# Storing the patch table in long runs, by two turns a tile, in an attention block with deformable convolution

**Profile.** One profiled execution on the slowest core, in us unless ns is written; L12 is line 12 of the kernel. 1 busy time (PEld: TensorE's weight loads), 2 busy tenths in 40 slices (PEclk: granted clock), 3 DMA queues, 4 the chain that ended last, 5 costly groups with the idle time before them and its releaser, 6 DMA issues.

```text
span 348.2 us, 4842 instructions; the slowest of 8 cores (343.5 to 348.2 us)
## 1 busy us (share of the span) xinstructions
PE 256.8 (74%) x1488; PEld 210.7 (61%) x1488; DVE 269.7 (77%) x577; ACT 187.7 (54%) x470; POOL 179.0 (51%) x183
## 2 busy tenths in 40 slices
PE   2969999999999999999999399841121743146727
PEld 1558988999889998889998365331111421124526
DVE  0679999899998999989998547579995666685824
ACT  1458799876988677878887431010222322232443
POOL 4354356432474232234442103888888888888720
PEclk9999999999999999999999889955555675558867
DMA  7392010000100001000000085656555566566730
GB/s 187 121 310 89 2 36 0 1 2 2 36 0 2 0 4 34 2 0 2 1 3 0 0 209 129 194 157 188 166 161 171 173 177 197 173 171 196 220 98 23
DMA packets 14441, 31.64 MB, mean 91 GB/s; under 512 B 1838, under 2 KB 7696, under 8 KB 14416
## 3 DMA queue, kind: packets, MB, share of 16 engines
q0 software_dynamic: 6480, 21.24, 20.9%
q1 hardware_dynamic: 7936, 10.10, 10.5%
HBM read 27.02 MB, written 3.13 MB: 87 GB/s over the span
## 4 chain that ended last, share of the span: by engine, by line
PE 43%; POOL 24%; issue 9%; DVE 8%; ACT 5%; DMA 5%; SPq 2%; another core or an unknown queue 2%; POOLq 0%; ACTq 0%; DVEq 0%
POOL patch L1233 24%; PE ps L533 15%; PE ps L474 9%; PE ps L466 9%; SPq L384 2%; PE ps L640 2%; DMA x_own<-in_x 2%; DVE e_lo L971 2%; PE ps L416 2%; PE ps L403 2%; DVE nmax L953 2%; PE ps L418 1%; DMA patch_table<-stage 1%; PE ps L417 1%
## 5 line engine op out<-in xcount | busy, mean ns | idle before, releaser
L1233 POOL DMA_INDIRECT patch<-patch_table,idx x81 | 97.9, 1208 | 36.4 <-issue 21.6
L1189 POOL TENSOR_SCALAR a_sb<-e_sb,rden 128x640 f32<-128x640 f32 x72 | 57.7, 802 | 93.3 <-DVE rden L961 93.2
L763 ACT ACTIVATE e_hi<-ps 128x256 fp32r<-128x256 f32 (+1 forms) x144 | 60.3, 438 | 24.8 <-PE ps L474 21.3
L971 DVE TENSOR_TENSOR e_lo<-ps,e_hi 128x256 fp32r<-128x256 f32 (+1 forms) x144 | 65.7, 482 | 6.4 <-ACT e_hi L763 4.5
L474 PE MATMUL ps<-w,a_sb 128*128 128x128 f32 x360 | 67.3, 274 | 0.5 <-DVE e_lo L971 0.4
L631 PE MATMUL ps<-w,samp 128*128 128x128 f32 x81 | 22.0, 398 | 58.7 <-DVE samp L1156 56.3
L1143 DVE TENSOR_TENSOR patch<-patch,wts 128x512 f32<-128x512 f32 (+2 forms) x29 | 39.2, 1351 | 25.9 <-DMA patch<-patch_table,idx 25.7
L751 ACT ACTIVATE e_sb<-ps,nmax 128x576 f32<-128x576 f32 x72 | 53.2, 739 | 5.5 <-DVE nmax L953 5.3
L466 PE MATMUL ps<-phi,theta 128*128 128x288 f32 x288 | 52.9, 306 | 3.0 <-DMA phi<-phi 1.8
L953 DVE TENSOR_REDUCE nmax<-ps 128x1 f32<-128x576 f32 x72 | 53.7, 748 | 1.6 <-PE ps L466 1.0
L631 PEld LDWEIGHTS ps<-w,samp 128*128 128x128 f32 x81 | 13.8, 198 | 67.9 <-DVE samp L1156 61.8
(11 more groups left out here) (99 smaller groups left out, 363.0 us busy)
## 6 DMA issues: line engine op xcount, KB each, us to landing
x_rest<-in_x SPq DMA_DIRECT2D x6, 576.0 KB, 7.2
patch<-patch_table,idx POOLq DMA_INDIRECT x81
phi<-phi SPq DMA_DIRECT2D x4, 288.0 KB, 3.0
patch_table<-stage SPq DMA_DIRECT2D x6, 192.0 KB, 4.3
patch_table<-stage SPq DMA_DIRECT2D x4, 256.0 KB, 4.6
x_own<-in_x SPq DMA_DIRECT2D x1, 576.0 KB, 8.0
wd<-in_w_conv SPq DMA_DIRECT2D x1, 576.0 KB, 7.8
x_own<-in_x SPq DMA_DIRECT2D x1, 384.0 KB, 6.2
```

Source lines behind the costliest of these rows:

```text
L763: act.activation(e_hi[:, u % 2, k0:k1, span], ps[:, turned_bank(n, part), 0:(k1 - k0) * CH].rearrange("p (k n) -> p k n", n=CH), ACT.Copy) ...
L971: dve.tensor_tensor(e_lo[:, u % 2, k0:k1, span], ps[:, turned_bank(n, part), 0:(k1 - k0) * CH].rearrange("p (k n) -> p k n", n=CH), e_hi[: ...
L1189: pool.tensor_scalar(a_sb[:, n % 4, :].rearrange("p (h m) -> p h m", h=2), with_twin(e_sb[:, n % 4, :]), rden[:, n % 4:n % 4 + 1], 0.0, AL ...
L1233: pool.indirect_dma_start(patch[:, n % NCH, k].rearrange("p j o -> p (j o)"), None, patches, bass.IndirectOffsetOnAxis(ap=idx[:, n * KK + ...
```

**Timings so far.**

- time, median of 3 runs: 349.19 us (347.86 to 351.41)
- the profiled execution: 350.04 us
- its span on the slowest core: 348.2 us
- span of the other cores: 343.5 to 347.6 us
- busy PE, DVE, ACT, POOL: 256.8, 269.7, 187.7, 179.0 us
- last matmul of the attention to first gather: about 193.9 to 213.6 us
- the gathers, first to last issue: 213.6 to 332.1 us

**Task.**

```python
def reference(x, ...):                       # x: 4 x 128 x 48 x 48
    # layer 0: non-local block
    g_x, phi_x = maxpool2x2(conv1x1(x, Wg, bg)), maxpool2x2(conv1x1(x, Wp, bp))
    theta_x = conv1x1(x, Wt, bt)
    a = softmax(einsum('bcn,bcm->bnm', theta_x, phi_x))
    y = einsum('bnm,bcm->bcn', a, g_x)
    x = batchnorm_train(conv1x1(y, Ww, bw)) + x      # statistics over all four images
    # layer 1: modulated deformable 3x3 convolution
    om = conv3x3(x, w_off, b_off)                    # 18 offsets and 9 masks a pixel
    cols = bilinear_gather(x, grid + offsets) * sigmoid(om[:, 18:])
    out = einsum('bckhw,ock->bohw', cols, w) + b
    return relu(batchnorm_running(out))
```

**Patch.** A stage tile now has two halves for each table row: the turned pixels and, from a second turn of `xp` shifted by one image row, the pixels below them. Within a group the columns are dealt to the turns in strides, so that each partition holds neighbouring table rows, and one store per group writes 2 to 4 KB a partition in one run. ScalarE copies the first half of every group and VectorE the second. Seven multiplications into an unused bank follow the last one of the attention. The pieces of rows end one image row later. GpSimd's affine waits for two residuals. The first offset piece is computed beside groups 2 to 4 in place of 3 to 5.

```diff
-ROW_ENDS = [min(H + 1, -(-end * CH // PW)) for end in TABLE_ENDS]
+ROW_ENDS = [min(H + 1, -(-(end * CH + PW) // PW)) for end in TABLE_ENDS]
-        stage = sb("stage", [CH, TT, C])
+        stage = sb("stage", [CH, TT, 2, C])
-        TAB_BANK = (0, 1, 2, 3, 0, 1)
+        TAB_BANK = ((0, 1), (2, 3))
+        def tab_bank(g, below):
+            return TAB_BANK[g % 2][below]
@@ sync
-            sp.dma_start(table[0:PW, 0:C], zeros[:, :]).then_inc(gaps_stored, 16)
-            sp.dma_start(table[TT * CH:TROWS, C:2 * C], zeros[:, :]).then_inc(gaps_stored, 16)
+            sp.dma_start(table[0:PW, :], zeros[:, :]).then_inc(gaps_stored, 16)
-                sp.wait_ge(*tab_copied_of(g))
-                for j, row in ((0, PW), (1, 0)):
-                    sp.dma_start(table[row + t0 * CH:row + t1 * CH, j * C:(j + 1) * C]
-                                 .rearrange("(q p) e -> p q e", p=CH), stage[:, t0:t1]).then_inc(tab_stored[g], 16)
+                for below in range(2):
+                    sp.wait_ge(tab_copied[below], g + 1)
+                sp.dma_start(table[PW + t0 * CH:PW + t1 * CH, :].rearrange("(p q) e -> p (q e)", p=CH),
+                             stage[:, t0:t1].rearrange("p q j e -> p (q j e)")).then_inc(tab_stored[g], 16)
@@ tensor
+                for _ in range(count):
+                    pe.matmul(side(UN), ident, x_own[:, 0:UN], start=True, stop=True)
+            stay_warm(7)
-                for h in range(g):
-                    if TAB_BANK[h] == TAB_BANK[g]:
-                        pe.wait_ge(*tab_copied_of(h))
-                for t in range(t0, t1):
-                    tr = pe.transpose(ps[:, TAB_BANK[g], (t - t0) * C:(t - t0 + 1) * C], xp[:, t * CH:(t + 1) * CH], ident)
-                tr.then_inc(tab_done, 1)
+                for below in range(2):
+                    if g >= 2:
+                        pe.wait_ge(tab_copied[below], g - 1)
+                    at = t0 * CH + below * PW
+                    columns = xp[:, at:at + (t1 - t0) * CH].rearrange("p (n q) -> p q n", q=t1 - t0)
+                    for q in range(t1 - t0):
+                        tr = pe.transpose(ps[:, tab_bank(g, below), q * C:(q + 1) * C], columns[:, q, :], ident)
+                    tr.then_inc(tab_done, 1)
-            beside = range(3, 6)
+            beside = range(2, 5)
@@ scalar
-                act.wait_ge(tab_done, g + 1)
+                act.wait_ge(tab_done, 2 * g + 1)
...
-                if g == 2:
-                    copy_table(0)
-            for g in range(2, NGRP, 2):
+                if g >= 2:
+                    copy_table(g - 2)
+            for g in range(NGRP - 3, NGRP):
                 copy_table(g)
@@ vector
-                dve.wait_ge(tab_done, g + 1)
+                dve.wait_ge(tab_done, 2 * g + 2)
...
-                if g == 2:
-                    copy_table(1)
-            for g in range(3, NGRP, 2):
+                if g >= 2:
+                    copy_table(g - 2)
+            for g in range(NGRP - 3, NGRP):
                 copy_table(g)
@@ gpsimd
             pool.wait_ge(bn_step, BN0_STEPS)
+            pool.wait_ge(x1_ready, 2)
```

More of the change, by code:

```diff
@@ L137, in deformable_nonlocal @@
         bn1 = sb("bn1", [C, 2])
-        zeros = sb("zeros", [PW, C])
+        zeros = sb("zeros", [PW, 2 * C])
         unused = sb("unused", [C, 3])
@@ L306, in table_tiles @@
             return ((0,) + TABLE_ENDS)[g:g + 2]
-        def tab_copied_of(g):
-            return tab_copied[g % 2], g // 2 + 1
+        def tab_bank(g, below):
+            return TAB_BANK[g % 2][below]
         def set_of(n):
@@ L568, in _, with stay_warm @@
             weigh(UNITS - 1, 0, len(TERMS), NCH - 1)
+            def stay_warm(count):
+                for _ in range(count):
+                    pe.matmul(side(UN), ident, x_own[:, 0:UN], start=True, stop=True)
+            stay_warm(7)
             def table_group(g):
@@ L613, in turn_offsets @@
                 pe.wait_ge(om_ready, PIECE_OF_SET[i])
-                for h in range(NGRP):
-                    if TAB_BANK[h] == OMT_BANK[i]:
-                        pe.wait_ge(*tab_copied_of(h))
+                for below in range(2):
+                    for g in range(2):
+                        if tab_bank(g, below) == OMT_BANK[i]:
+                            pe.wait_ge(tab_copied[below], NGRP)
                 for c in range(c0, c1):
@@ L806, in copy_table @@
                 t0, t1 = table_tiles(g)
-                act.wait_ge(tab_done, g + 1)
-                act.activation(stage[:, t0:t1, :], ps[:, TAB_BANK[g], 0:(t1 - t0) * C].rearrange("p (q e) -> p q e", e=C),
-                               ACT.Copy).then_inc(tab_copied[0], 1)
+                act.wait_ge(tab_done, 2 * g + 1)
+                act.activation(stage[:, t0:t1, 0, :], ps[:, tab_bank(g, 0), 0:(t1 - t0) * C]
+                               .rearrange("p (q e) -> p q e", e=C), ACT.Copy).then_inc(tab_copied[0], 1)
             def copy_offsets(i):
@@ L1047, in copy_table @@
                 t0, t1 = table_tiles(g)
-                dve.wait_ge(tab_done, g + 1)
-                dve.tensor_copy(stage[:, t0:t1, :], ps[:, TAB_BANK[g], 0:(t1 - t0) * C].rearrange("p (q e) -> p q e", e=C))\
-                    .then_inc(tab_copied[1], 1)
+                dve.wait_ge(tab_done, 2 * g + 2)
+                dve.tensor_copy(stage[:, t0:t1, 1, :], ps[:, tab_bank(g, 1), 0:(t1 - t0) * C]
+                                .rearrange("p (q e) -> p q e", e=C)).then_inc(tab_copied[1], 1)
             def mask_halo(row, side, col):
@@ L1224, in _ @@
             patches = table[:, :].rearrange("r (e i) -> (r e) i", i=1)
-            pool.wait_ge(gaps_stored, 2 * 16)
+            pool.wait_ge(gaps_stored, 16)
             for g in range(NGRP):
-                pool.wait_ge(tab_stored[g], 2 * 16)
+                pool.wait_ge(tab_stored[g], 16)
             for j, (n, i, k0, k1) in enumerate(TAP_GROUPS):
```

**Predicted.** The prediction took the patch table's stores to bound the start of the gathers. Long-run stores and faster turns bring the first gather 3.7 us sooner, so 349.2 - 3.7 = 345.5 us, range 343.5 to 347.8.

**Outcome.** Faster: a run takes 0.59% less time than it did.

| | before | after |
|---|---|---|
| time, median of 20 runs | 350.16 us | 347.77 us |
| ratio of the undisturbed runs, 95% interval | | 0.9941 (0.9916 to 0.9965) |
| span of the profiled execution, slowest core | 348.2 us | 345.0 us |
| last statistics instruction to first gather, mean of 8 cores | 19.45 us | 16.86 us |
| the same, lowest and highest core | 18.99, 19.88 us | 16.80, 17.03 us |

In some executions of either kernel a part of the chip runs slower; the medians hold these, the ratio leaves them out. Of 349.2 us it is 2.1 us (0.0059 x 349.2), between 1.2 and 2.9 by its interval. The stretch that the change touches starts with the last instruction of the batch statistics, at 193.93 us on core 3 before and at 194.48 on core 6 after, so positions are given from there ("after the statistics"). In it every core gains, 2.59 us on the mean.

A forecast was written before the change was run, and what follows sets the result against it.

The forecast's parts named there:

- the table's stores, not arithmetic, end the stretch before: Before the first gather: last store issued at 208.27 us, landing 4.39 later, gather at 213.61; patch table sets the end.
- the last copy at about 205.5 us: Last copy into the stage, ending at 206.54 us before, was estimated to end at about 205.5 us.
- faster turns pay for their number: TensorE's turns into the stage: 19 more, but about 0.12 us each and not the 0.25 of the first nine.
- the estimated 0.12 us a turn: TensorE's turns into the stage: with the clock up, each costs about 0.12 us, not 0.25.
- the writes at some 350 GB/s from 201.3 us: Table stores: 2.49 MB need 7.1 us, begin at about 201.3, run short of data in between, end at about 209.
- the index list no longer binds: First index list, ending at 209.68 us before, comes a little sooner and no longer holds the first gather.
- The forecast gather: First gather starts 0.95 us after the writes end, at 209.9 us, 3.7 us sooner than before.
- VectorE's first residual freed by 0.5 us: Before the turns: GpSimd's piece waits, which frees VectorE's first residual for perhaps 0.5 us.
- the gathers carry nearly all of it to the end: GpSimd's chain of 81 gathers, issued almost without a pause, passes nearly all of the 3.7 us to the end.
- The slower outcome of the forecast: TensorE's 38 strided turns at 0.25 us or more delay the last copy 2 to 3 us: about 351 us; no separate chance.

**Why the prediction was right in its direction and too large.**

The forecast was 345.5 us, 3.7 us less than before; 2.1 us less were measured. The cause of the gain is a pair: stores in long runs, and a TensorE clock that stays up for the turns which those stores need. From the last statistics instruction to the first gather 19.45 us passed before and 16.86 after, means of 8 cores. With the stores alone put back to 512-byte pieces (twelve for six) it was 18.36 us; with the seven multiplications alone left out, so that the clock fell, 18.80. The two bring less apart than together. The old kernel given the multiplications and GpSimd's wait had its last copy 2.2 us sooner, and its first gather only 1.21 us sooner, since twelve short stores still followed one another; the long stores without the multiplications brought 0.65. The Trainium skill ("TensorE: Matmul & The Clock Gate", What's actually happening) puts the clock down to recent work of the array, and the granted clock agrees, 0.50 in the first nine turns before and 1.00 after.

Point by point:

- **The forecast: the table's stores, not arithmetic, end the stretch before.** Right. The chain of waits ran through the stores from 200.44 us to the landing at 212.66.
- **The forecast: the last copy at about 205.5 us, which is 11.57 after the statistics, because faster turns pay for their number.** This is the step that failed: it came at 13.46, 1.9 us later. The faster turns did nearly pay for their number, as the last copy had come at 13.17 before, but nothing was left over. In the old kernel with the clock kept up the last copy came at 10.96, and the changed kernel's added work on TensorE took 2.5 us of that back. Its 38 turns and three parts of the offset convolution made a chain of 7.95 us in which TensorE never paused. At the estimated 0.12 us a turn the 38 would take 4.56 us; they took 5.40, 0.142 each. Neighbouring turns did start 0.11 to 0.12 us apart, but at the start of each series of turns two lay 0.19 to 0.22 apart, and from its last one 0.2 to 0.3 us passed to what followed. The forecast also left out that the change puts the convolution's last part, 0.94 us, in front of the last group's turns: with that part put back behind them the last copy came at 12.48. The two make 0.84 and 0.98 of the missing 1.9 us, and with 13 turns left out the last copy came at 12.27.
- **The forecast: the writes at some 350 GB/s from 201.3 us, done at about 209, which is 15.1 after the statistics.** The rate was low, as 384 GB/s was seen where stores followed closely, but with the late copy the rate hardly mattered. The writes began sooner than forecast, 6.49 us after the statistics and not 7.4, and waited for data: the last store left 0.06 us behind the copy and landed in 2.53, at 16.07 after the statistics on the slowest core.
- **The forecast: the index list no longer binds.** Too strong. It was ready at 15.70, and once the last copy was made 1 us sooner, the first gather came only 0.37 us sooner and its chain ran through the list. The forecast gather, 15.97 after the statistics, was therefore out of reach with the list where it was, as 0.9 us more pass from list to gather (15.62 to 16.50).
- **The forecast: VectorE's first residual freed by 0.5 us.** Right: 0.43 us were lost when GpSimd's wait was taken out.
- **The forecast: the gathers carry nearly all of it to the end.** Borne out within the interval: 2.59 us in the stretch, 2.1 (1.2 to 2.9) in the time. From the first gather to the last instruction 132.2 us passed before and 131.8 after, means of 8 cores. The gathers themselves take 117.9 to 124.2 us from core to core in the two executions, more spread than the gain, so a loss of a few tenths there would not be seen.
- **The sum.** 3.7 us were forecast at the first gather and 2.59 measured. The missing 1.1 is the last copy's 1.9 us, partly made good by the shorter way behind it (3.40 us measured, 4.4 forecast); the last 0.2 is that the forecast was worked out on one core, whose stretch was 19.68 us before, and the mean of all was 19.45.
- **The slower outcome of the forecast, turns that read in strides at half speed.** It did not happen. At the full clock strided turns started 0.11 to 0.12 us apart, and the old kernel's turns without strides 0.11.

What stays open. The length of the runs and the number of the stores were changed together, so which of the two brings the 1.5 us is not shown. And stores in 512-byte pieces of the new stage are written faster than the old ones: 11.9 us from the first store to the first gather, and 12.6 in the old kernel with the clock kept up, at 286 to 287 GB/s on the eight cores against 235 to 254 with the queues full. The order in which the pieces lie in the table differs between them; that this is the reason was not tested.

**What to carry to other kernels.**

When a change trades transfers for work on another engine, add up that engine's whole run between the same two points, with everything that is ordered into it, and not only the price of the new instructions. Two waits that end within half a microsecond of each other, here the stores and the index list, cap what either repair can bring; give both their time before summing a gain. A filler that keeps TensorE's clock up brings most where the work behind it is on the path: taking it out here cost 1.94 us, while adding it to the kernel with the old stores brought at most 1.21, with GpSimd's wait.

**What was not expected of the hardware.**

- GpSimd's pause between two gathers goes by the core: the 80 pauses sum to 24.4 us on cores 0, 2, 4 and 6 and to 21.6 on cores 1, 3, 5 and 7, in both kernels alike. Comparing the slowest core of one trace with that of another, here an odd one with an even one, shows 2.8 us that have nothing to do with the change.
- Stores of the same 2.49 MB differ in rate with the queues full. From 3 us behind the first store to 1 us before the last landing, the eight cores wrote 237 to 257 GB/s in the kernel before and 286 to 287 from the new stage, both in pieces of 512 bytes, and 378 to 387 in runs of 2 to 4 KB with 25 turns.
- The stretch is steady across cores where the clock stays up, and not where it falls. The last copy ends 13.45 to 13.47 us after the statistics on the eight cores of the changed kernel and 10.95 to 10.96 in the old one with the multiplications; without them it ends at 15.15 to 15.63 and, in the kernel before, at 12.37 to 14.03.
